# Layer 0 of a two-layer block: float32 products in place of split float16 ones, and a shifted schedule

## The edit

In layer 0's attention, router and shared experts the weights stay float32, and each product of three float16 matmuls becomes one float32 matmul. The splitting steps of ScalarE and VectorE for these operands go. The rounding of the weights ahead of the first stage goes; each piece is awaited by the matmuls of group 0. The normalised rows of the second half are turned in float32 from `xn`. The rows for the routed experts are still split, and so is the context for layer 1. VectorE adds the two parts of the rotated queries, and the scores take two matmuls for each block, not four. The slots of the second half move three to six forward. In the third stage the gathers of group 0 write six buffers, which VectorE adds; the token rows are loaded one group sooner.

```diff
-                    product(pe, ringf.bank(f"{s}{m}")[:, :],
-                            [(weight(w_hi, f"w{s}0", dt * D + m * P, P), weight(w_lo, f"w{s}0", dt * D + m * P, P),
-                              a_hi[:, dt, :], a_lo[:, dt, :]) for dt in range(DT)]).then_inc(ringf.full, 1)
+                    for dt in range(DT):
+                        mm = pe.matmul(ringf.bank(f"{s}{m}")[:, :], weight0(f"w{s}0", dt * D + m * P, P), src[:, dt, :],
+                                       start=dt == 0, stop=dt == DT - 1)
+                    mm.then_inc(ringf.full, 1)
...
-                        for n in range(4):
-                            mm = pe.matmul(bank[:, kt * SEQ:SEQ + kt * P], rot["k"][:, n % 2, keys], rot["q"][:, n, queries],
-                                           start=n == 0, stop=n == 3)
+                        for n in range(2):
+                            mm = pe.matmul(bank[:, kt * SEQ:SEQ + kt * P], rot["k"][:, n, keys], rot["q"][:, n, queries],
+                                           start=n == 0, stop=n == 1)
...
-                def high_x(dt):
+                def turned_x(dt):
                     ringf.wait_full(act, g, f"x{dt}")
                     if g > 0:
                         ringf.wait_full(act, g - 1, "q1")
-                    nc.scalar.activation(xt_hi[:, dt, :], ringf.bank(f"x{dt}")[:, :], ACT.Copy, scale=SX) \
-                      .then_inc(x_high.sem, 1)
+                    nc.scalar.activation(xt[:, dt, :], ringf.bank(f"x{dt}")[:, :], ACT.Copy) \
+                      .then_inc(ringf.reader(f"x{dt}"), 1)
...
-                def low_x(dt):
-                    low_of_bank(dve, ringf, x_high, g, f"x{dt}", f"x{dt}", xt_hi[:, dt, :], xt_lo[:, dt, :], SX)
+                def sum_q():
+                    for m in range(2):
+                        ringf.wait_read(dve, g, f"q{m}")
+                    for n in range(2):
+                        ins = V.tensor_tensor(rot["q"][:, n, :], rot["q"][:, n, :], rot["q"][:, 2 + n, :], ALU.add)
+                    ins.then_inc(summed.sem, 1)
...
-            NORM_AT, ROW_AT, F_AT, ROUTE_AT = 52, 61, 64, (74, 77, 80, 83, 86)
+            NORM_AT, ROW_AT, F_AT, ROUTE_AT = 52, 61, 61, (69, 72, 75, 78, 81)
+            LOGITS_AT = F_AT + 5
             LAST_STEP = 3
-            UP_AT, UP_STEP, DOWN_LAG = 72, 5, 8
-            RANK_AT, SLOT_AT, WEIGH_AT, SEND_AT, X_OUT_AT = 88, 91, 87, 93, 99
+            UP_AT, UP_STEP, DOWN_LAG = 68, 5, 8
+            RANK_AT, SLOT_AT, WEIGH_AT, SEND_AT, X_OUT_AT = 83, 86, 82, 88, 93
...
-                        + [(F_AT, turn_f, 0, "f_hi"), (F_AT + 3, turn_f, 1, "f_lo"), (F_AT + 7, logits)]
+                        + [(F_AT + dt, turn_f, dt) for dt in range(DT)] + [(LOGITS_AT, logits)]
...
                 def moments_x():
-                    for s in y_added:
-                        dve.wait_ge(s, 16 * TOP_K * (g + 1))
+                    if g == 0:
+                        dve.wait_ge(x_in[0], 16)
+                        rows = x_tok[0][:, :, :].rearrange("p t d -> p (t d)")
+                        for k in range(TOP_K):
+                            if k % 2 == 0:
+                                dve.wait_ge(y_got[k // 2], 2 * TT * 16)
+                            dve.drain()
+                            V.tensor_tensor(rows, rows, y_first[k], ALU.add)
+                        dve.drain()
+                    else:
+                        for s in y_added:
+                            dve.wait_ge(s, 32 * TOP_K * g)
...
                     for tt in range(TT):
-                        add_routed(pool, 0, k, tt)
+                        nc.gpsimd.indirect_dma_start(y_first[k][:, tt * D:(tt + 1) * D], None, ys[:, :],
+                                                     bass.IndirectOffsetOnAxis(y_row[:, tt, k:k + 1], axis=0)) \
+                          .then_inc(y_got[k // 2], 16)
```

More of the change, by code:

```diff
@@ L224, in constants @@
     angle = pos[:, None] * freqs[None, :]
-    undo = np.float32(SR / (SX * SW))
+    undo = np.float32(SR)
     put("cq", (np.cos(angle) * scale * undo).T)
@@ L269, in build @@
         layer0 = whole.enter_context(ExitStack())
-        w0_hi, w0_lo = (sb(f"w0_{n}", [P, WCOLS[0]], F16, layer0) for n in ("hi", "lo"))
-        w_hi, w_lo = (w0_hi, w1_hi), (w0_lo, w1_lo)
+        w0 = sb("w0", [P, WCOLS[0]], to=layer0)
+        w_hi, w_lo = (None, w1_hi), (None, w1_lo)
         w_routed = sb("w_routed", [P, (EXPERTS + 1) * 2 * RCOLS], F16, layer0)
@@ L306, in build @@
         with ExitStack() as first:
-            stage = sb("stage", [P, STAGES, STAGE[0]], to=first)
             block = first.enter_context(nc.Block())
@@ L318, in _ @@
                 for s in range(STAGES):
-                    sp.dma_start(stage[:, s, :], weights0[:, s * n:(s + 1) * n]).then_inc(loaded[s], 16)
+                    sp.dma_start(w0[:, s * n:(s + 1) * n], weights0[:, s * n:(s + 1) * n]).then_inc(loaded[s], 16)
             @block.scalar
@@ L324, in _ @@
                 nc.scalar.activation(tanh_g[:, :], gate_in[:, :], ACT.Tanh).then_inc(tanh_done, 1)
[L325 to L328, removed]
             @block.vector
@@ L341, in _ @@
                       .then_inc(setup_done, 1)
[L342 to L347, removed]
         def parts3(a_hi, a_lo, b_hi, b_lo):
@@ L398, in build @@
                                     for n in ("var_eps", "rstd", "shift"))
-            xt_hi, xt_lo = (sb(f"xt_{n}", [P, DT, T], F16, first) for n in ("hi", "lo"))
+            xt = sb("xt", [P, DT, T], to=first)
             rot = {s: sb(f"rot_{s}", [P, 4, T], to=first) for s in "qk"}
@@ L410, in build @@
             x_share = [r[:, :, D:] for r in x_whole]
-            xf_hi, xf_lo = (sb(f"xf_{n}", [P, DT, T], F16, first) for n in ("hi", "lo"))
+            xf = sb("xf", [P, DT, T], to=first)
             expo = sb("expo", [P, TT, EXPERTS], to=first)
@@ L430, in build @@
             slot_row = [sb(f"slot_row{p}", [P, TT, TOP_K], I32, first) for p in range(2)]
-            hid = sb("hid", [P, 2, T], to=first)
-            hid_hi, hid_lo = (sb(f"hid_{n}", [P, 2, T], F16, first) for n in ("hi", "lo"))
+            NH = 4
+            hid = sb("hid", [P, NH, T], to=first)
             TURN = 36
             K_AT, X_AT, V_AT, Q_AT, S_AT, O_AT = 6, 10, 13, 19, 38, 46
-            NORM_AT, ROW_AT, F_AT, ROUTE_AT = 52, 61, 64, (74, 77, 80, 83, 86)
+            NORM_AT, ROW_AT, F_AT, ROUTE_AT = 52, 61, 61, (69, 72, 75, 78, 81)
+            LOGITS_AT = F_AT + 5
             LAST_STEP = 3
-            UP_AT, UP_STEP, DOWN_LAG = 72, 5, 8
-            RANK_AT, SLOT_AT, WEIGH_AT, SEND_AT, X_OUT_AT = 88, 91, 87, 93, 99
+            UP_AT, UP_STEP, DOWN_LAG = 68, 5, 8
+            RANK_AT, SLOT_AT, WEIGH_AT, SEND_AT, X_OUT_AT = 83, 86, 82, 88, 93
             acc = psum[0:2]
@@ L455, in build @@
             ctx_high, ctx_low = Signal(sem("a_ctx_high"), [0]), Signal(sem("a_ctx_low"), [0])
-            x_high = Signal(sem("a_x_high"), ["x0", "x1"])
-            turned = Signal(sem("a_turned"), [0])
+            turned, summed = Signal(sem("a_turned"), [0]), Signal(sem("a_summed"), [0])
             row_high, row_low = Signal(sem("a_row_high"), [0]), Signal(sem("a_row_low"), [0])
@@ L529, in steps_pe, with weight0, project @@
             def steps_pe(pe, g):
-                def project(s, m, a_hi, a_lo):
+                def weight0(name, start, n):
+                    at = WEIGHTS[name][1] + start
+                    if g == 0:
+                        for s in range(at // STAGE[0], (at + n - 1) // STAGE[0] + 1):
+                            pe.wait_ge(loaded[s], 16)
+                    return w0[:, at:at + n]
+                def project(s, m, src):
                     ringf.wait_free(pe, g, f"{s}{m}")
                     if s == "k":
-                        pe.wait_ge(ctx_low.sem, ctx_low.at(g, 0))
+                        pe.wait_ge(ctx_in, 16 * (g + 1))
                     else:
@@ L550, in values @@
                         tt = 2 * n + half
[L551 to L554, removed]
+                        for dt in range(DT):
+                            mm = pe.matmul(ringf.bank(f"v{n}")[:, half * D:(half + 1) * D],
+                                           ctx_t[:, dt, tt * P:(tt + 1) * P], weight0("wv0", dt * D, D),
+                                           start=dt == 0, stop=dt == DT - 1)
                     mm.then_inc(ringf.full, 1)
@@ L560, in scores @@
                     pe.wait_ge(turned.sem, turned.at(g, 0))
-                    for m in range(2):
-                        ringf.wait_read(pe, g, f"q{m}")
+                    pe.wait_ge(summed.sem, summed.at(g, 0))
                     bank = ringm.bank(f"s{b}")
@@ L582, in mix, with turn_f @@
                     mm.then_inc(ringm.full, 1)
[L584 to L595, removed]
+                def turn_f(dt):
+                    pe.wait_ge(normed[1].sem, normed[1].at(g, 0))
+                    ringm.wait_free(pe, g, f"f{dt}")
```

(66 more changed lines are left out.)

43 lines of the change are left out of this document (16 added, 27 removed).

## The computation

```
# x: 16 sequences x 256 tokens x 256 features, float32
x = x + tanh(g_xattn[0]) * L0_xattn(layernorm(x), ctx, ctx)   # xpos rotation of q and k, decay mask, no softmax
x = x + tanh(g_ffn[0])   * L0_ffn(layernorm(x))               # router: top 4 of 8 groups, top 6 of 32 experts;
                                                              # h = relu(x @ up)**2, h @ down; plus 4 shared experts
x = x + tanh(g_xattn[1]) * L1_xattn(layernorm(x), ctx, ctx)   # 16 heads, softmax
x = x + tanh(g_ffn[1])   * L1_ffn(layernorm(x))               # relu**2, then 5 spiking steps
```

## The kernel as it stood

| what | before |
|---|---|
| median of three runs | 1508.25 us (1508.16 to 1512.91) |
| the profiled execution | 1514.23 us, span 1512.4 us |
| TensorE busy | 1052.6 us (70%), 8815 matmuls |
| VectorE busy | 887.0 us (59%) |
| ScalarE busy | 693.8 us (46%) |
| GpSimd busy | 590.9 us (39%) |
| mean granted TensorE clock | 0.832 |

### Profiler output for the unedited kernel

How to read it: one execution, slowest core, us unless ns; L and a number is a source line. 1 busy time by engine, 2 the same in 40 slices (tenths; PEclk the granted TensorE clock), 3 DMA queues, 4 the chain that set the end, 5 groups by cost and what they waited for, 6 DMA issues and landing times. The chain is left out here.

```text
span 1512.4 us, 25868 instructions
## 1 busy us (share of the span) xinstructions
PE 1052.6 (70%) x8815; PEld 714.2 (47%) x8815; DVE 887.0 (59%) x2026; ACT 693.8 (46%) x1204; POOL 590.9 (39%) x572
## 2 busy tenths in 40 slices
PE   2685665755764259999971345679887978898775
PEld 1453343434442148888860112345454545455454
DVE  3463553644535637788771255577777677777543
ACT  2332322422324337787750114355665656565552
POOL 1116446355256521111108777838382828000000
PEclk9887878777866569999995558799898989899887
DMA  7505325122022268998965566546464636111110
GB/s 282 227 33 201 119 87 205 55 95 103 32 96 100 85 207 304 340 340 292 324 249 96 83 105 128 92 108 106 109 103 102 112 91 110 45 44 44 35 33 14
DMA packets 126575, 201.84 MB, mean 133 GB/s; under 512 B 21488, under 2 KB 71280, under 8 KB 125936
## 3 DMA queue, kind: packets, MB, share of 16 engines
q1 hardware_dynamic: 89584, 146.68, 28.9%
q0 software_dynamic: 36864, 53.50, 16.8%
HBM read 102.86 MB, written 84.15 MB: 124 GB/s over the span
## 5 line engine op out<-in xcount | busy, mean ns | idle before, releaser
L1856 POOL DMA_INDIRECT x_tok<-ys,y_row x192 | 306.0, 1594 | 81.1 <-issue 56.4
L1751 DVE TENSOR_REDUCE row_max<-bank 128x2 f32<-128x512 f32 x256 | 164.7, 685 | 74.7 <-PE bank L1500 64.8
L1025 POOL DMA_INDIRECT xs<-w_hi,slot_row x144 | 145.9, 1013 | 89.7 <-DVE slot_row L910 48.1
L1640 ACT ACTIVATE prob<-bank 128x512 f32<-128x512 f32 x256 | 137.7, 589 | 87.6 <-PE bank L1523 74.6
L357 PE MATMUL bank<-xf_hi,w_hi 128*128 128x256 f16 (+1 forms) x320 | 108.7, 340 | 24.2 <-DVE xf_lo L1800 12.1
L1500 PE MATMUL bank<-k_stack,q_stack 48*128 48x256 f16 x512 | 56.6, 302 | 97.2 <-DVE row_max L1751 90.9
L357 PE MATMUL bank<-xf_lo,w_hi 128*128 128x256 f16 (+1 forms) x320 | 109.1, 341 | 7.5 <-issue 7.4
L357 PE MATMUL bank<-xf_hi,w_lo 128*128 128x256 f16 (+1 forms) x320 | 108.5, 339 | 7.1 <-issue 7.1
L1278 POOL COPY row_share<-row_tile 128x2 f32 x128 | 32.9, 288 | 199.4 <-DMA row_tile<-xs 190.7
L1868 POOL TENSOR_TENSOR rstd_f<-var_eps_f,minus_half 128x2 f32<-128x2 f32 x16 | 14.4, 898 | 240.2 <-DVE var_eps_f L1703 240.2
L568 PE MATMUL bank<-rot_q,rot_k 128*128 128x256 f32 (+1 forms) x256 | 58.5, 400 | 55.7 <-ACT expo L722 54.2
(11 more groups left out here) (215 smaller groups left out, 2800.3 us busy)
## 6 DMA issues: line engine op xcount, KB each, us to landing
row_tile<-xs SPq DMA_DIRECT2D x128, 288.0 KB, 4.1
ys<-y_tile SPq DMA_DIRECT2D x128, 256.0 KB, 4.0
xs<-zeros SPq DMA_DIRECT2D x32, 288.0 KB, 4.8
w_routed<-in_weights_r SPq DMA_DIRECT2D x4, 2048.0 KB
inverse<-den_mid SPq DMA_DIRECT2D x64, 128.0 KB
ctx_t<-in_ctx SPq DMA_DIRECT2D x8, 512.0 KB
ct_mid<-ct SPq DMA_DIRECT2D x8, 512.0 KB
ct<-ct_mid SPq DMA_DIRECT2D x8, 512.0 KB, 4.8
```

Of the source, the lines that this page charges most:

```text
L1025: nc.gpsimd.indirect_dma_start(xs[:, :], bass.IndirectOffsetOnAxis(slot_row[p][:, tt, k:k + 1], axis=0), x_whole[g % 3][:, tt, :], None) \
L1640: nc.scalar.activation(prob[:, h % NPR, :, :], seconds.bank((n, h))[:, :], ACT.Exp, scale=float(HD) ** -0.5).then_inc(seconds.reader((n, h ...
L1751: V.tensor_reduce(row_max[n % PAIR][:, :, m, j], firsts.bank((n, 2 * j + m))[:, :].rearrange("p (q k) -> p q k", q=2), AX_X, ALU.max).then ...
L1856: nc.gpsimd.indirect_dma_start(x_tok[g % NXT][:, tt, :], None, ys[:, :], bass.IndirectOffsetOnAxis(y_row[:, g * TT + tt, k:k + 1], axis=0) ...
```

## Timing with the edit

The edit saved 6.4% of the run time.

The kernel after took 1413.25 us, median of ten runs (1406.06 to 1422.42), beside 1509.34 us for the kernel before on the same chip (ten runs, 1505.47 to 1515.39). The ratio is 0.9364, 95% interval 0.9334 to 0.9394: faster, and by about twice the forecast. The profiled spans are 1512.4 and 1411.2 us, 101.2 us apart.

What follows compares the result with a forecast made beforehand. TensorE's order of work, through waits as much as work, was taken to bound the first stage's turns; 13 us lost and about 8 gained gave 40 us over eight turns, plus small terms: 1462 us, range 1425 to 1505.

Steps and rivals of the forecast that it cites:

- the wait for the exponential stays: First stage: TensorE's wait for the exponential, 54.2 us in six times, was to remain, the second half reaching it with less work.
- The forecast's 5 us a turn: First stage: a turn loses 13 us and gains about 8, so 5 us net, 40 us over eight full turns.
- Two of its terms: First stage, each turn: less work before the exponential, about 2.5 us, and one more up product inside its wait, near 2 us.
- The sooner slots: First stage's second half: the slots let one more up product fall into the exponential's wait, near 2 us a turn.
- Prices of the products: First stage, TensorE: one float32 product for three float16 costs 0.26 us more at 512 columns, 0.13 at 256; about 8 a turn.
- the halving: First stage: the scores, 7.05 us a turn, take half the products, so 3.5 us less.
- The wait for the low part of the turned rows: First stage: TensorE's wait for VectorE's low part, 24.4 us in five times, goes: 4.9 us less a turn.
- The start: Ahead of the first stage: without weight rounding, the start, along with the shorter last turn, may give a few us more.
- The third stage's term: Group 0's gathers no longer wait 4.4 us for token rows; VectorE's last additions give much back, leaving 2 us.
- The way to the other side: First stage: low-clock float32 products add 14 us a turn, the exponential's wait doesn't help; about 1550 us; slower by over 0.3%: 0.10.

## Afterwards

### Why the prediction was right in its direction and short by half

The kernel took 1413.25 us; 1462 was forecast, with a range down to 1425. The direction and most prices were right. The step that failed was "the wait for the exponential stays", and under it the reading of what that wait was; the cost of the row sends, which made it, stood in the sum at nothing.

**The main cause.** While GpSimd issues a group's 24 row sends (a stretch of 34 to 38 us in a turn of the first stage), TensorE gets through some 105 instructions, though they differ in size: 105 in each of three turns of the kernel before, 103, 106 and 112 in three of the kernel after. The change makes a turn's work of fewer and longer instructions, 146 and not 219, so that after the sends 37 to 45 are left and not 115, and it takes away the wait for VectorE's low part, which stood in that remainder. With 4 sends for each group and not 24 the kernel before took 1388.45 us and the kernel after 1339.63, 48.8 us apart and not 96.1: about half of the gain, and about what the forecast lacked, goes through the sends. By turns, the 20 sends left out cost 57.9 - 42.5 = 15.4 us in the kernel before and 46.8 - 38.1 = 8.7 us in the kernel after. A turn got 11.1 us shorter, and 6.7 us of that is this smaller cost; the other 4.4 us is what the change is worth with few sends.

**Luck.** The forecast's 5 us a turn and 47 us in all come near the 4.4 and 48.8 us with few sends, but in part by luck. Two of its terms, 4.5 of the 13 us that a turn was to lose, were to come out of the wait for the exponential, which the kernel before with few sends hardly has. And of the 48.8 us the seven turns between the first and the last exponential give 29.0, where eight turns were to give 40; 8.8 came from the start and 11.7 from the third stage, where "a few" and 2 were forecast.

**The wait for the exponential.** It was read as a limit of the order of work, which a shorter second half only eats into. It was a sign of the sends: with few of them ScalarE of the kernel before waited there 0.4 us at most, and up to 13.5 with all. Nor was it a limit by itself: with two thirds of the router's products left out of the kernel before, the wait fell from 68.7 to 17.0 us over the run and the time from 1510.77 to only 1504.01 us, since most of the delay moved to ScalarE's next instructions (the hidden layer's activations waited 160.9 and not 129.1 us, the values' copies 69.8 and not 58.3). In the kernel after, 35.8 us of that wait are left.

**The sooner slots.** They were to hide one more up product in that wait, 2 us a turn. With the slots alone put back the kernel after took 1410.04 us, no different from 1413.25. This term is nothing that the runs can see.

**Prices of the products.** One float32 product in place of three float16 ones was to cost 0.26 us more at 512 columns and 0.13 at 256. It took 0.90 and 0.47 us, and three float16 ones start over 0.65 and 0.33 us, so the terms are 0.25 and 0.14: right. TensorE's work in a turn grew only by 1.7 us (37.0 to 38.7), as the scores halved (7.05 us at a granted clock of 0.78, then 2.88 at 1.00) and the rows' second turning went. With four score products for each block in the changed kernel, and without VectorE's sum, it took 1429.79 us, 2.1 us a turn more, where 3.5 was forecast for the halving.

**The wait for the low part of the turned rows.** 4.9 us a turn was to go, and the wait did go. How much of it came through can't be told apart from the rest. In the kernel before, with two of the four score products left out and this wait kept, the time hardly moved (1505.24 us beside 1510.77).

**The start and the third stage.** "A few" us for the start was 9.3: the first exponential came at 65.74 and not at 75.04 us. TensorE's first product began at 16.06 and not at 24.94 us, where it had waited for VectorE's low part of the context. The third stage's term, 2 us, was 10.7. What was forecast there held: the gathers no longer wait for the token rows (the first began 0.7 us into the stage and not 5.6), and VectorE's additions give 2.1 us back (6.6 us and not 4.5 from the last gather's end to the norm's scale). The larger part lies in the gathers, which got no price: those of group 0 no longer add into the rows. In the kernel before they stood 1.84 us apart, and here is where they ended, in GpSimd's timeline:

```profile
835.29 1.54 POOL L1856 DMA_INDIRECT x_tok<-ys,y_row  x1 [0.30 <-issue]
837.14 1.54 POOL L1856 DMA_INDIRECT x_tok<-ys,y_row  x1 [0.30 <-issue]
843.18 1.04 POOL L1864 TENSOR_TENSOR rstd<-var_eps,minus_half 128x4 f32<-128x4 f32 x1 [4.49 <-DVE var_eps L1703]
```

In the kernel after, from the first of them:

```profile
699.21 1.00 POOL L1869 DMA_INDIRECT prob<-ys,y_row  x1 [17.02 <-issue]
...
727.99 0.94 POOL L1869 DMA_INDIRECT mixed<-ys,y_row  x1 [0.30 <-issue]
729.23 0.94 POOL L1869 DMA_INDIRECT mixed<-ys,y_row  x1 [0.30 <-issue]
736.78 1.05 POOL L1847 TENSOR_TENSOR rstd<-var_eps,minus_half 128x4 f32<-128x4 f32 x1 [6.61 <-DVE var_eps L1676]
```

Each took some 0.95 us and not 1.54, and they stand about 1.25 us apart; from the start of the first to that of the last it is 30.0 us and not 42.6. The norm's scale of group 0 came 38 us after the stage's begin (736.78 - 698.5) and not 54 (843.18 - 789.0). About 5 of these 16 us were lost again later in the stage.

**The way to the other side.** TensorE's low clock was to cost up to 14 us a turn. The granted clock of the first stage rose, from 0.76 to 0.84 on average, in the changed kernel, in which the engine was idle less. A part of what the sends cost may itself be the clock: a turn of the kernel before had 0.77, and with few sends 0.87 to 0.90.

**What stays open.** Why the sends hold TensorE was not found, and an instruction has no even price under them: 0.53 us or more for the router's products in the kernel before, but 2.1 us from start to start for four score instructions of 128 columns in the changed kernel with four score products (268.78 to 275.12 us), beside 0.33 us on average. In four turns of the kernel before the exponential came 0.9 us after GpSimd began its first instruction that is no send (251.52 after 250.64 us), so that a break in the sends may let TensorE go; with two thirds of the router's products left out it came 8 us ahead of that break (297.38 and 305.26 us), so no break is needed. Whether the size of a row or the pace of the sends matters was not tried, nor sends issued by another engine. The rest of the turn after the sends got shorter by 10 to 15 us in the changed kernel, and how this divides between fewer instructions and the lost wait for the low part was not run apart within the full change.

### What to carry to other kernels

A long wait of one engine for another is not yet the limit: look at what else runs through all of the waiting, count instructions as well as busy time in that stretch, and compare it with a stretch without it. Where an engine gets through a fixed number of instructions, make them fewer and larger, and then see whether a wait for data sets the length of what remains. To price a suspect, take most of it out of both kernels: the difference between the two differences says how much of the gain goes through it.

### What was not expected of the hardware

Under GpSimd's indirect sends of rows TensorE's progress went by the number of instructions more than by their columns: 103 to 118 instructions in 34.2 to 38.3 us in 15 stretches of five kernels, about 3 in a us, with 16.5 to 32.2 us of work in them. A turn of the kernel before with few sends had 218 in 41.5 us, 5 in a us, and one of the kernel after 146 in 37.9, 4 in a us. It is neither the load on the DMA engines nor every DMA of GpSimd. In one wait of the kernel before the sends' packets were the only ones, 31.2% of the engines' time, and TensorE stood as long as in other turns. The second stage has 0.88 of the DMA engines busy and TensorE at work in 217.2 of 227.7 us, and gathers that add, issued by GpSimd each 1.85 us in the third stage of the kernel before, leave TensorE 341 instructions in 41 us:

```profile
1029.00:1070.00 41.00, 37.41 (x341) 22.58 (x340) 30.14 (x52) 25.73 (x47) 30.09 (x20) 0.92 0.60 103
```

Under the sends TensorE's records run ahead of its work, or of the signal that it is done. In the kernel after the router's 16 instructions start at 246.03 us and their records end at 247.97, but ScalarE, which waits for them, began only at 255.65:

```profile
255.65 0.28 ACT L703 ACTIVATE expo<-bank 128x128 f32<-128x128 f32 x1 [9.72 <-remote]
```

The Trainium skill, page "Perfetto Trace Analysis", section "Tensor Engine Instruction (MATMUL, LD_WEIGHTS)", says that the profiler works out the end of such an instruction from its size and the delay of SBUF, and does not observe it. The trace agrees in so far as the recorded end lies 7.7 us ahead of ScalarE's start; but the 16 recorded starts lie ahead of it too, so an end that is worked out does not by itself account for the 7.7 us.
